# Six-term bf16 attention stacks: the rows of each stack numbered by dimension first and by term second

## The chip, the cores and the metric

The kernel runs on one core of a Trainium2 chip. The metric is the device time of one execution in microseconds; the times of the kernel before are those of three runs. The profile is one execution taken by the hardware profiler; its lines name engines as PE (TensorE), PEld (TensorE's weight loads), DVE (VectorE), ACT (ScalarE), POOL (GpSimd) and SP (SyncE).

## The reference

One transformer block on 8 batches of 256 tokens with 256 features: cross attention with 16 heads of 16 dimensions, then a ternary linear layer on fake-quantised activations.

```python
q = split_heads(layernorm(x) @ Wq + bq)      # 16 heads of 16
k = split_heads(ctx @ Wk + bk)
v = split_heads(ctx @ Wv + bv)
attn = softmax(einsum('bhqd,bhkd->bhqk', q, k) * 16 ** -0.5)
x = x + einsum('bhqk,bhkd->bhqd', attn, v) (heads joined) @ Wo + bo
h = layernorm(x)
scale = max(act_scale, 1e-05)
h = clip(round(h / scale), -127, 127) * scale
x = x + h @ (ternary_weight - 1).T + bias
```

## The kernel before

The scores are computed on TensorE in bf16, with near-float32 accuracy, from *stacks*. A float32 q or k is split into three bf16 parts (hi, mid, lo; `parts["q"]`, printed as `qp` in the trace, and `parts["k"]`, printed as `kp`). Each part is a tile of 128 partitions by 512 elements of bf16, 1 KB a partition: the 16 dimensions of 16 heads, 8 partitions to a dimension. A term of the product q·k is one part of q times one part of k. Since the contraction runs over partitions, one matmul sums several terms at once when the parts stand under each other: a stack has 16 partitions for each term, and for each partition 16 heads by 256 tokens, 8 KB.

There are two kinds of stack. The *small* stacks `qsm` and `ksm` hold three terms in partitions 64 to 111 (partitions 0 to 63 are zeros); `scores` (line 880) multiplies them to get rough scores, of which VectorE takes the row maximum (`row_max`, line 669, tile `negmax`). The *whole* stacks `qst` and `kst` hold six terms in partitions 0 to 95, and in partitions 96 and 97 the shift by the maximum against ones; `shifted_scores` (line 896) multiplies them to get the transposed scores that ScalarE exponentiates (line 592).

Parts get into stacks by copies from SBUF to SBUF on SP's DMA queue, one copy of 128 KB for each term: in `small_stack` three for q and three for k, in `whole_stack` six for q and six for k, so 18 in each batch and 144 in all. The source of a copy is the whole part tile, 128 partitions of 1 KB; its destination is 16 partitions of 8 KB. Which 16 is said by `block_rows(t, first)`: for term t the partitions from `first + 16 t` to `first + 16 t + 15`.

All engines work through one software pipeline over the batches, written as `iteration(i)` with 16 steps s: the shifted scores and the exponentials are of batch i, the small scores of batch `new` = i + 1, the projections and the parts of batch `prep` = i + 2, and the end of the attention and the ternary layer of batches `last` = i − 1 and `fed` = i − 2. Batches in the middle run in a loop of the program. Each engine's order is the order of the code. SP issues in one iteration: the context of a later batch, six copies of `qst` for `new`, two shift rows, six copies of `kst`, three of `qsm` for `prep` (two as soon as the hi part is there, one after the mid part, which GpSimd makes), two shift rows, three of `ksm`, and the store of the output. At step 0 TensorE waits for all six small copies before it starts the small scores of the next batch; in its order of work everything of the iteration stands behind that wait:

```python
pe.wait_ge(small_in[new.par], 2 * SMALL * 16 * (new.half + 1))
...
scores(new, s // GROUP, s % GROUP, HEADS * new.n + s)
```

The same place for the whole stacks is the wait on `stacks_in` ahead of `shifted_scores` at step 0. The first two batches run ahead of the loop, directly behind the loads of the inputs.

Of the kernel before, what the change touches and what calls it, by code (L numbers as in the profile page):

```python
# [47 lines left out]
HD = DIM // HEADS  # L48
# [6 lines left out]
TERMS = 6  # L55
# [4 lines left out]
SMALL = 3  # L60
ZERO_ROWS = P // 2
# [26 lines left out]
def wait(engine, sem, value):  # L88

    if not isinstance(value, int) or value > 0:  # L90
        engine.wait_ge(sem, value)
# [60 lines left out]
def schedule(engine, iteration):  # L152

    n = FIRST
    while n <= LAST:
        if n == LOOP[0]:
            with engine.Fori(LOOP[0] // 2, LOOP[1] // 2) as half:
                iteration(Batch(half, 0))
                iteration(Batch(half, 1))
            n = LOOP[1]  # L160
        else:
            iteration(Batch(n // 2, n % 2))
            n += 1


def build(nc, x, ctxT, wq, bq, wk, bk, wv, bv, wo, bo, wfT, bf, act_scale, out):
    with ExitStack() as stack_:
        def sb(name, shape, dt=F32):
            return stack_.enter_context(nc.sbuf_tensor(name, shape, dt))
# [7 lines left out]
        def sem(name):  # L177
            return stack_.enter_context(nc.semaphore(name))
# [34 lines left out]
        parts = {n: [[sb(f"{n}p{i}_{par}", [P, DT * SEQ], BF16) for i in range(3)] for par in range(2)] for n in "qk"}  # L213
# [54 lines left out]
        stacks_in, small_in = ([sem(f"{w}_in{par}") for par in range(2)] for w in ("stacks", "small"))  # L268
# [25 lines left out]
        def over_partitions(v):  # L294

            return bass.AP(v.tensor, v.offset, [[0, P], [1, v.shape[0]]])
# [3 lines left out]
        @block.sync  # L300
        def _(sp):
            def weights(dst, src):
                return sp.dma_start(dst[:], src.rearrange("(t p) n -> p t n", p=P))

            sp.dma_start(x_s[:, 0], x_d[:, 0]).then_inc(x0_in, 16)
            sp.dma_start(ctx_s[0][:], ctx_d[:, :, 0]).then_inc(ctx_in[0], 16)
            weights(wk_s, wk).then_inc(wk_in, 16)
            sp.dma_start(bk_s[:], bk).then_inc(wk_in, 16)
            weights(wq_s, wq).then_inc(wq_in, 16)
            sp.dma_start(bq_s[:], bq).then_inc(wq_in, 16)  # L310
            sp.dma_start(x_s[:, 1], x_d[:, 1]).then_inc(x1_in, 16)
            sp.dma_start(ctx_s[1][:], ctx_d[:, :, 1]).then_inc(ctx_in[1], 16)
            weights(wv_s, wv).then_inc(wv_in, 16)
            sp.dma_start(bv_s[:], bv).then_inc(wv_in, 16)


            sp.dma_start(x_s[:, 2:BATCHES], x_d[:, 2:BATCHES]).then_inc(x_in, 16)
            weights(wo_s, wo).then_inc(late_in, 16)
            weights(wf_i, wfT).then_inc(late_in, 16)
            sp.dma_start(bo_s[:], over_partitions(bo)).then_inc(late_in, 16)  # L320
            sp.dma_start(bf_s[:], over_partitions(bf)).then_inc(late_in, 16)
            sp.dma_start(scale_in[:], over_partitions(act_scale)).then_inc(late_in, 16)

            def block_rows(t, first=0):
                return slice(first + t * HD, first + (t + 1) * HD)

            def small_stack(name, dst, order, part, b):

                sp.wait_ge(*((hi_made[name], b.n + 1), (mid_made[name], b.n + 1))[part])
                for t in [t for t in range(SMALL) if order[t] == part]:
                    sp.dma_start(dst[b.par][block_rows(t, ZERO_ROWS), :, :], parts[name][b.par][part][:]).then_inc(small_in[b.par], 16)  # L333

            def whole_stack(name, dst, order, b):

                wait(sp, t_done, HEADS * (b.n - 1))
                for t in sorted(range(TERMS), key=lambda t: order[t]):
                    if order[t] == 2 and 2 not in order[:t]:
                        sp.wait_ge(lo_made[name], b.n + 1)  # L340
                    sp.dma_start(dst[b.par][block_rows(t), :, :], parts[name][b.par][order[t]][:]).then_inc(stacks_in[b.par], 16)

            def shift_rows(b, g):
                sp.wait_ge(shift_made, TURNS * b.n + g + 1)
                heads = slice(g * TURN, (g + 1) * TURN)
                sp.dma_start(qst[b.par][CORE:CORE + 1, heads, :], shift_hi[:, g, :]).then_inc(shift_in[g], 16)  # L346
                sp.dma_start(qst[b.par][CORE + 1:CORE + 2, heads, :], shift_lo[:, g, :]).then_inc(shift_in[g], 16)  # L347

            def iteration(i):
                new, last, prep, fed = i + 1, i + -1, i + 2, i + -2  # L350
                if i.exists() and prep.exists():

                    sp.wait_ge(ctx_t_made, i.n + 1)
                    sp.dma_start(ctx_s[i.par][:], ctx_d[:, :, prep.n]).then_inc(ctx_in[i.par], 16)
                if new.exists():
                    whole_stack("q", qst, Q_PARTS, new)
                if i.exists():
                    shift_rows(i, 1)
                if new.exists():
                    whole_stack("k", kst, K_PARTS, new)  # L360
                if prep.exists():
                    small_stack("q", qsm, Q_PARTS, 0, prep)
                    small_stack("q", qsm, Q_PARTS, 1, prep)
                if new.exists():
                    shift_rows(new, 0)
                if prep.exists():
                    small_stack("k", ksm, K_PARTS, 0, prep)
                    small_stack("k", ksm, K_PARTS, 1, prep)
                if fed.exists():
                    if isinstance(fed.n, int) and fed.n == BATCHES - 1:  # L370
                        for s in range(ST):
                            sp.wait_ge(out_made, ST * fed.n + s + 1)
                            sp.dma_start(out_d[:, fed.n, s], x_s[:, fed.n, s]).then_inc(stored, 16)
                    else:
                        sp.wait_ge(out_made, ST * (fed.n + 1))
                        sp.dma_start(out_d[:, fed.n], x_s[:, fed.n]).then_inc(stored, 16)

            schedule(sp, iteration)
            sp.wait_ge(stored, 16 * (BATCHES - 1 + ST))
# [693 lines left out]
```

## Time and profile before

| | us |
|---|---|
| median of 3 runs | 233.84 |
| the three runs | 233.84, 235.65, 232.49 |
| span of the profiled execution, first to last instruction | 231.9 |
| PE busy in it | 195.9 (84%) |
| DVE busy in it | 170.6 (74%) |
| ACT busy in it | 132.2 (57%) |
| POOL busy in it | 116.7 (50%) |

The page gives for the profiled execution the span alone. The three times include what lies around a span, and stand 0.6 to 3.8 us above it, the median 1.9 us. Busy shares are averages over stages; what waits for what is read from the chain of work that ended last and from the idle time in front of single instructions. "PEclk" is TensorE's granted clock as a share of 2.4 GHz. A DMA share is the mean busy share of the core's 16 DMA engines; it can pass 1, as packets of one engine overlap.

### The profile page before, as it was taken

How to read it: one execution, taken by the hardware profiler on the slowest of the kernel's cores; microseconds unless marked ns; L12 is line 12 of the kernel's file. 1: busy time of each engine (PE TensorE's matmuls, PEld its weight loads, DVE VectorE, ACT ScalarE, POOL GpSimd, SP SyncE). 2: the span in 40 equal slices, each digit the busy share in tenths (PEclk: the TensorE clock that was granted, in tenths of full speed). 3: DMA queues.
4: the chain of work that ended last, by engine and by line, in shares of the span. 5: the costliest groups of instructions: out<-in, count | busy, mean ns of one | idle time of the engine just before them, and what ended most of it. 6: DMA issues, size and time to landing. Idle time of an engine off the chain costs nothing.

```text
span 231.9 us, 5240 instructions
## 1 busy us (share of the span) xinstructions
PE 195.9 (84%) x1663; PEld 138.3 (60%) x1667; DVE 170.6 (74%) x409; ACT 132.2 (57%) x283; POOL 116.7 (50%) x125
## 2 busy tenths in 40 slices
PE   7763985799589996999799959998999779888881
PEld 2531763667347774787577837865778556546540
DVE  5881778367938685798799966988999598654583
ACT  2621331487419862886499627864986568686111
POOL 7758259125632486448654855386548612340530
PEclk9998599799959997999999988999999999999998
DMA  6999996969992969596689495977987585100111
GB/s 176 337 269 130 133 132 105 143 93 126 123 137 42 130 105 153 69 131 106 153 138 115 98 180 76 133 112 164 130 108 116 130 131 67 45 1 3 45 45 45
DMA packets 29954, 27.11 MB, mean 117 GB/s; under 512 B 3568, under 2 KB 29936, under 8 KB 29936
## 3 DMA queue, kind: packets, MB, share of 16 engines
q1 hardware_dynamic: 29936, 26.89, 72.6%
q8 instruction: 10, 0.16, 0.4%
q14 instruction: 8, 0.07, 0.2%
HBM read 5.77 MB, written 2.10 MB: 34 GB/s over the span
## 4 chain that ended last, share of the span: by engine, by line
PE 36%; DVE 18%; DMA 17%; SPq 12%; issue 8%; ACT 5%; POOL 3%; DVEq 0%; ACTq 0%; POOLq 0%
DMA ksm<-kp 14%; SPq L333 8%; PE ps_m L908 8%; PE ps_s L880 6%; PE ps_m L840 6%; PE ps_t L896 6%; DVE negmax L669 5%; PE ps_m L830 4%; PE ps_m L926 3%; SPq L346 2%; SPq L347 2%; DMA bk_s<-in_bk 2%; PE ps_m L868 2%; DVE z L701 1%; POOL qp L423 1%
## 5 line engine op out<-in xcount | busy, mean ns | idle before, releaser
L669 DVE TENSOR_REDUCE negmax<-ps_s 128x2 f32<-128x512 f32 x128 | 85.2, 684 | 35.6 <-PE ps_s L880 35.0
L592 ACT ACTIVATE probs<-ps_t 128x512 f32<-128x512 f32 x128 | 74.2, 592 | 44.7 <-PE ps_t L896 44.4
L880 PE MATMUL ps_s<-ksm,qsm 112*128 112x256 bf16 x256 | 51.7, 288 | 17.9 <-DMA ksm<-kp 14.0
L896 PE MATMUL ps_t<-qst,kst 98*128 98x256 bf16 x256 | 50.9, 282 | 3.0 <-DMA qst<-shift_lo 2.4
L880 PEld LDWEIGHTS ps_s<-ksm,qsm 112*128 112x128 bf16 x256 | 25.0, 102 | 26.1 <-issue 13.8
L908 PE MATMUL ps_m<-probs,vx 128*32 128x256 f32 x512 | 35.5, 396 | 1.2 <-ACT probs L592 1.1
L896 PEld LDWEIGHTS ps_t<-qst,kst 98*128 98x128 bf16 x256 | 19.9, 100 | 21.5 <-issue 11.8
L418 POOL TENSOR_TENSOR rstd<-ve,half_neg 128x2 f32<-128x2 f32 x16 | 11.1, 696 | 35.3 <-DVE ve L609 35.3
L439 POOL TENSOR_TENSOR ctx_t<-ctx_s,ctx_cut 128x512 fp32r<-128x512 f32 x8 | 10.2, 1277 | 26.2 <-DVE ctx_cut L624 26.2
L445 POOL TENSOR_TENSOR onT_t<-onT,onT_cut 128x512 fp32r<-128x512 f32 x7 | 9.4, 1338 | 27.3 <-DVE onT_cut L624 27.3
L908 PEld LDWEIGHTS ps_m<-probs,vx 128*32 128x32 f32 x512 | 13.8, 110 | 14.0 <-issue 8.3
L812 PE MATMUL ps_t<-zero 128*128 128x512 bf16 x57 | 15.4, 413 | 1.5 <-POOL zero L383 1.3
L830 PE MATMUL ps_m<-xnT,wq_s 128*128 128x256 f32 x64 | 16.5, 382 | 0.1
L516 ACT ACTIVATE oT<-ps_m 128x256 f32<-128x256 f32 x32 | 12.1, 378 | 7.1 <-PE ps_m L908 7.1
L423 POOL TENSOR_TENSOR kp<-kf,kp 128x512 bf16<-128x512 f32 x8 | 9.4, 1175 | 9.6 <-DVE kp L656 9.6
L523 ACT ACTIVATE xn<-x_s,nmr,rstd 128x256 f32<-128x256 f32 (+1 forms) x16 | 8.6, 587 | 7.8 <-DVE nmr L620 7.8
L423 POOL TENSOR_TENSOR qp<-qf,qp 128x512 bf16<-128x512 f32 x8 | 9.3, 1158 | 7.1 <-DVE qp L656 7.1
L830 PEld LDWEIGHTS ps_m<-xnT,wq_s 128*128 128x128 f32 x64 | 11.0, 190 | 2.1 <-ACT xnT L544 1.0
L467 POOL TENSOR_TENSOR xbo<-x_s,attn_bias 128x256 f32<-128x256 f32 x16 | 11.5, 739 | 0.0
L459 POOL TENSOR_TENSOR x2b<-x,bf_s 128x256 f32<-128x256 f32 x16 | 11.3, 729 | 0.1
L812 PEld LDWEIGHTS ps_t<-zero 128*128 128x128 bf16 x60 | 5.9, 104 | 8.3 <-issue 2.6
L840 PE MATMUL ps_m<-wv_h,ctx_h 128*128 128x256 f32 x32 | 9.2, 374 | 1.9 <-ACT wv_h L528 1.9
(105 smaller groups left out, 360.4 us busy)
## 6 DMA issues: line engine op xcount, KB each, us to landing
qst<-qp SPq DMA_DIRECT2D x48, 128.0 KB, 5.1
kst<-kp SPq DMA_DIRECT2D x48, 128.0 KB, 4.9
qsm<-qp SPq DMA_DIRECT2D x24, 128.0 KB, 4.3
ksm<-kp SPq DMA_DIRECT2D x24, 128.0 KB, 4.1
ctx_s<-in_ctxT SPq DMA_DIRECT2D x8, 256.0 KB, 4.0
out<-x_s SPq DMA_DIRECT2D x7, 256.0 KB, 2.2
x_s<-in_x SPq DMA_DIRECT2D x1, 1536.0 KB, 7.9
x_s<-in_x SPq DMA_DIRECT2D x2, 256.0 KB, 3.3
```

Source lines behind the costliest of these rows:

```text
L333: sp.dma_start(dst[b.par][block_rows(t, ZERO_ROWS), :, :], parts[name][b.par][part][:]).then_inc(small_in[b.par], 16)
L423: nc.gpsimd.tensor_tensor(parts[name][b.par][1][:], full[name][:], parts[name][b.par][0][:], op=ALU.subtract).then_inc(mid_made[name], 1)
L467: nc.gpsimd.tensor_tensor(xbo[:, s], x_s[:, last.n, s], attn_bias[:], op=ALU.add).then_inc(xbo_made, 1)
L516: nc.scalar.activation(oT[b.par][:, g, :], ps[f"pv{g}"][:, 0:SEQ], ACT.Copy).then_inc(oT_made, 1)
L592: nc.scalar.activation(probs[:, s % RING, :], ps_t[s % 2][:].rearrange("p k q -> p (k q)"), ACT.Exp, scale=SCALE).then_inc(exp_done, 1)
L669: nc.vector.tensor_reduce(negmax[:, h // TURN, s, h % TURN:h % TURN + 2], scored[:], axis=AX.X, op=ALU.max, negate=True).then_inc(s_read, 1)
L812: nc.tensor.matmul(dst, zero[:, 0:P], zero[:], start=True, stop=True)
L830: last = nc.tensor.matmul(ps[name][:, m * SEQ:(m + 1) * SEQ], w[:, d, m * P:(m + 1) * P], src[:, d, :], start=d == 0, stop=d == DT - 1)
L840: last = nc.tensor.matmul(dst, l, r, start=n == 0, stop=n == len(pairs) - 1)
L880: last = nc.tensor.matmul(ps_s[filled_bank][:, j, :], qsm[b.par][0:SMALL_ROWS, h, s * P:(s + 1) * P], ksm[b.par][0:SMALL_ROWS, h, :], star ...
L896: last = nc.tensor.matmul(ps_t[h % 2][:, k, :], kst[b.par][0:STACK, h, k * P:(k + 1) * P], qst[b.par][0:STACK, h, :], start=True, stop=True)
L908: last = nc.tensor.matmul(ps[f"pv{g}"][32 * j:32 * j + 32, 0:SEQ], vx[b.par][:, k, h, :], probs[:, h % RING, k * SEQ:(k + 1) * SEQ], start ...
```

## The change

The rows of every stack are numbered by dimension first and by term second. Term t of a whole stack, which had the 16 neighbouring partitions 16 t to 16 t + 15, now has every sixth partition: t, t + 6, ... t + 90. Term t of a small stack, which had 16 neighbouring ones from 64 + 16 t, now has every third: 64 + t, 67 + t, ... 109 + t. q and k stacks are numbered alike, so each matmul sums the same products in another order of partitions. The number of copies, their order, their sources, their bytes, their waits and every instruction of the other engines are as they were; the two shift rows keep partitions 96 and 97.

```diff
-            def block_rows(t, first=0):
-                return slice(first + t * HD, first + (t + 1) * HD)
+            def term_rows(t, terms, first=0):
+
+                return slice(first + t, first + terms * HD, terms)
...
-                    sp.dma_start(dst[b.par][block_rows(t, ZERO_ROWS), :, :], parts[name][b.par][part][:]).then_inc(small_in[b.par], 16)
+                    sp.dma_start(dst[b.par][term_rows(t, SMALL, ZERO_ROWS), :, :], parts[name][b.par][part][:]).then_inc(small_in[b.par], 16)
...
-                    sp.dma_start(dst[b.par][block_rows(t), :, :], parts[name][b.par][order[t]][:]).then_inc(stacks_in[b.par], 16)
+                    sp.dma_start(dst[b.par][term_rows(t, TERMS), :, :], parts[name][b.par][order[t]][:]).then_inc(stacks_in[b.par], 16)
```

## Rows read from the trace of the kernel before

**Rows 1.** The page, DMA queues: packets, MB, share of 16 engines' span

```profile
q1 hardware_dynamic: 29936, 26.89, 72.6%
```

**Rows 2.** The page, the chain that ended last, by line

```profile
DMA ksm<-kp 14%; SPq L333 8%; PE ps_m L908 8%; PE ps_s L880 6%; PE ps_m L840 6%; PE ps_t L896 6%; DVE negmax L669 5%; PE ps_m L830 4%; PE ps_m L926 3%; SPq L346 2%; SPq L347 2%; DMA bk_s<-in_bk 2%; PE ps_m L868 2%; DVE z L701 1%; POOL qp L423 1%
```

**Rows 3.** The chain in order of time, its DMA pieces: start us, us, what

```profile
15.93 7.06 DMA ksm<-kp
...
58.57 6.22 DMA ksm<-kp
...
85.36 3.52 DMA ksm<-kp
...
108.48 4.14 DMA ksm<-kp
...
131.83 4.11 DMA ksm<-kp
...
154.97 4.20 DMA ksm<-kp
...
177.06 4.26 DMA ksm<-kp
```

**Rows 4.** PE in order of time around step 0: start, us, line, [idle before <-releaser]

```profile
23.13 1.01 PE L880 MATMUL ps_s<-ksm,qsm 112*128 112x256 bf16 x4 [3.88 <-DMA ksm<-kp]
...
41.85 0.38 PE L880 MATMUL ps_s<-ksm,qsm 112*128 112x256 bf16 x2 [2.31 <-issue]
...
62.45 0.46 PE L896 MATMUL ps_t<-qst,kst 98*128 98x256 bf16 x2 [1.83 <-DMA qst<-shift_lo]
64.84 0.61 PE L880 MATMUL ps_s<-ksm,qsm 112*128 112x256 bf16 x2 [1.93 <-DMA ksm<-kp]
...
89.00 0.39 PE L880 MATMUL ps_s<-ksm,qsm 112*128 112x256 bf16 x2 [1.97 <-DMA ksm<-kp]
...
112.74 0.39 PE L880 MATMUL ps_s<-ksm,qsm 112*128 112x256 bf16 x2 [1.50 <-DMA ksm<-kp]
...
136.06 0.39 PE L880 MATMUL ps_s<-ksm,qsm 112*128 112x256 bf16 x2 [2.41 <-DMA ksm<-kp]
...
159.29 0.39 PE L880 MATMUL ps_s<-ksm,qsm 112*128 112x256 bf16 x2 [1.08 <-DMA ksm<-kp]
...
181.36 0.39 PE L880 MATMUL ps_s<-ksm,qsm 112*128 112x256 bf16 x2 [1.22 <-DMA ksm<-kp]
```

**Rows 5.** Busy time by stretch: loads alone, then small stacks, then stacks

```profile
9.00:12.00 3.00, 3.00 (x21) 2.43 (x20) 2.46 (x3) 1.29 (x3) 2.94 (x2) 1.00 1.09 362
...
18.00:21.00 3.00, 1.25 (x6) 0.39 (x4) 1.10 (x1) 1.09 (x2) 2.86 (x3) 1.00 1.16 113
...
24.00:27.00 3.00, 3.00 (x16) 2.59 (x16) 2.13 (x4) 0.66 (x2) 0.00 (x0) 0.50 1.14 137
```

**Rows 6.** DMA in 144 to 154 us, 40 slices of 0.25 us

```profile
GB/s 0 0 115 225 180 168 238 148 131 111 102 98 127 152 111 115 111 152 127 102 103 160 127 106 90 86 184 139 107 127 148 115 107 66 45 193 193 78 54 0
```

**Rows 7.** SP in order of time, 147 to 163 us: start, us, issues

```profile
153.65 1.92 SPq L333 DMA_DIRECT2D ksm<-kp  x3
```

**Rows 8.** Line 333, the copies into the small stacks

```profile
DMA to landing us min/median/max: 3.3/4.1/7.1
```

**Rows 9.** Five cycles: us, PE, PEld, DVE, ACT, POOL busy, PEclk, DMA, GB/s

```profile
64.80:88.90 24.10, 22.16 (x192) 16.07 (x192) 16.61 (x36) 15.85 (x35) 12.11 (x12) 0.90 0.77 106
88.90:112.60 23.70, 22.23 (x200) 16.65 (x200) 19.06 (x49) 16.07 (x35) 13.11 (x14) 0.93 0.80 107
112.60:136.00 23.40, 20.79 (x200) 15.76 (x200) 20.11 (x50) 16.07 (x35) 14.29 (x15) 1.00 0.76 133
136.00:159.20 23.20, 22.16 (x200) 16.87 (x200) 18.60 (x45) 16.15 (x35) 13.02 (x13) 0.93 0.77 113
159.20:181.30 22.10, 20.73 (x200) 15.68 (x200) 19.45 (x47) 16.08 (x35) 13.60 (x14) 1.00 0.83 134
```

**Rows 10.** DVE in order of time, 157 to 163 us

```profile
159.72 0.69 DVE L669 TENSOR_REDUCE negmax<-ps_s 128x2 f32<-128x512 f32 x1
```

**Rows 11.** The page, DMA issues: KB each, median us to landing

```profile
out<-x_s SPq DMA_DIRECT2D x2, 128.0 KB, 1.8
```

## The prediction

> **What bounds the kernel now.** I began with the page's queues and chain. SP's queue keeps the 16 DMA engines busy for 72.6% of the span although it moves only 26.89 MB [rows 1], and the largest single entry of the chain is a transfer inside the chip, the copies into `ksm` with 14%, with SP's issues of them as the second, 8% [rows 2]. TensorE's lines come behind it, the largest with 8%. So this is a kernel that waits for copies once in each cycle. The chain in order of time shows it seven times: the last `ksm` copy is issued, and 3.52 to 7.06 us later TensorE goes on [rows 3]. Third, TensorE's own order of time tells how much of this is idle: in front of the first small scores of a batch it sat idle 3.88, 2.31, 1.93, 1.97, 1.50, 2.41, 1.08 and 1.22 us, and 1.83 us more at 62.45 for a shift row that stood behind copies in the queue [rows 4]. That is 18.1 us; the 2.31 is labelled "issue", but the code there waits for the same six copies, so I count it in.
>
> Then the question is why copies are slow. With loads in the queue, the engines were full (share 1.09) and moved 362 GB/s; with small stacks in it they were just as full (1.16) and moved 113; with stacks of both kinds 137 [rows 5]. The engines are thus not short of work but are held up inside a copy. The load's pieces go to all 128 partitions, the copy's to 16 neighbouring ones. The rows of 0.25 us show more: when a burst of copies meets an empty queue, it starts at 225, 180, 168 and 238 GB/s and sinks to about 100 to 130 after a microsecond and a half [rows 6]. So reading the parts can go at some 200 GB/s at least, and something behind the reads, the writes, stops up. Reading SBUF at a higher rate is also seen in the stores of the output, where 128 KB land in 1.8 us [rows 11], against at least 3.3 us for a copy of the same size [rows 8].
>
> **The change part by part.** It alters only where the bytes of the 144 copies land. Number, order, issue and waits of all instructions stay, and the matmuls contract over the same number of partitions. I cost these at nothing, with one exception, the issue time, which is a rival below.
>
> *One copy.* A copy is 131 kB. In a full queue, at 113 and 137 GB/s [rows 5], it takes 1.16 and 0.96 us; I take the mean, 125 GB/s and 1.05 us. After the change its 16 rows lie spread over 46 to 91 partitions. The trace has no such copy, so I bound it: at best the rate of the loads, 362 GB/s, 0.36 us; at worst a rate as now. I see no way in which spread rows write more slowly than neighbouring ones, but the trace excludes none, so 113 GB/s and 0.11 us lost is the other end. I take 190 GB/s, 0.69 us, nearest to the burst's first slices [rows 6], because the read side there is what the change doesn't touch, and because SP issues three copies in 1.92 us, one in 0.64 [rows 7], which caps a burst at 205 GB/s anyway. That saves 0.36 us a copy.
>
> The Trainium skill, SBUF — State Buffer, section "Door 1: The DMA port swizzle", says that DMA reaches SBUF by 16 ports which follow from the partition's number, so that partitions 0 to 15 reach four ports and about 109 GB/s. The 113 GB/s of the small stacks agree. By its formula every sixth of 96 rows puts at most two on a port, every third of rows 64 to 111 up to three and on eight ports only; from its 27.2 GB/s a port I estimate 0.6 us for a whole-stack copy and 0.9 us for a small one. By that the small copies, which are the ones waited for, save 0.15 us each in place of 0.36, and the sum of landings below would be some 6 us in place of 10.
>
> *The landings on the path.* (a) First batch: six copies one behind another from a queue full of loads, 7.06 us from the last issue to landing [rows 3]: 6 × 0.36 = 2.2 us. (b) The wait at 41.85: three `ksm` copies back to back, which I put like (d), 0.9 us. (c) The landing of 6.22 us at 58.57 [rows 3]: here the copies of `kst` and `qsm` were still in the engines. At 0.69 us a copy they drain as fast as SP issues them, so this becomes a landing of the later kind: 4.2 − 0.9 = 3.3, a gain of 2.9, and with it goes most of the 1.83 us for the shift row. (d) Four landings of 4.11 to 4.26 us [rows 3], the last of three copies issued back to back: 3 × 0.36 = 1.1, but these bursts begin in a queue that is nearly empty and so partly at the fast rate; 0.9 each, 3.6. (e) The 3.52 at 85.36 [rows 3] is a copy issued alone: 0.4. Sum 2.2 + 0.9 + 2.9 + 3.6 + 0.4 = 10.0 us. At the fast end (0.69 us saved a copy) the sum is limited by the idle time itself, 18.1; at the slow end it is a loss of 1 to 3.
>
> *TensorE's clock.* Cycles have the granted clock 0.90, 0.93 and 0.93 where the waits were 3.76 in two parts, 1.97 and 2.41 us, and 1.00 where they were 1.50 and 1.08 [rows 4, 9]; in the stretch from 24 to 27 us, behind the wait of 3.88, it stands at 0.50 throughout, the lower of its two levels, 1.2 GHz [rows 5]. The three cycles with a fall took 24.1, 23.7 and 23.2 us, mean 23.7; the two without 23.4 and 22.1, mean 22.75 [rows 9]. A fall costs about 0.9 us here. If each wait shrinks by 0.4 to 2.9, four of the five falls should go (the waits of 1.97 and 2.41 come to about 1.5, which the clock stood through at 112.74): 3.6 us. Bounds: nothing, and 5 × 0.9 = 4.5.
>
> *What is late next.* VectorE. It is busy 18.6 to 20.1 us of a full loop cycle of 22.1 to 23.7 [rows 9], and at 159.72 it begins the first maximum of a batch with no idle time ahead of it, 0.4 us after the scores were begun [rows 10, 4]: there earlier scores find it still in the statistics of a later batch. I take 0.4 us off each of the five cycles, 2.0. SP is no bound while an issue stays at 0.64: 18 copies are 11.5 us of a cycle. The whole stacks land earlier too, but no wait of the chain from 64 us on is for them, so that is worth nothing more. From 182 us on only one batch of whole stacks is copied, and the last 40 us have no copies; they stay.
>
> Sum: 10.0 + 3.6 − 2.0 = 11.6 us. Against the profiled span, 231.9, this gives 220.3; the median stands 1.9 above that span, so 233.84 − 11.6 = 222.2.
>
> **The rivals.**
>
> *The landing is latency, not rate.* If a copy's time is set by what an engine needs for one 1 KB piece from SBUF to SBUF, wherever it goes, nothing changes: 233.8. For it: even the fastest landing is 3.3 us [rows 8], so most of a landing is not transfer. A rule of the same kind is in the Trainium skill, DMA: Bandwidth & Descriptors, section "Anatomy of one DMA", stated for transfers that GpSimd issues: about 2 us of each are fixed and the rest goes by bytes; by that, as an estimate, 1.3 us of the shortest landing and 2.2 of the usual one could go at most. Against it: the fast first slices of a burst [rows 6], and 113 GB/s with full engines [rows 5]. A milder form is the read side stopping up soon after the writes are freed: 0.1 to 0.15 us saved a copy, a third of the sum, 230.
>
> *VectorE or the chain's other parts take it all back.* The landing gets shorter but cycles stay near 22.1, the best one now: (24.1 + 23.7 + 23.4 + 23.2 + 22.1) − 5 × 22.1 = 6.0 us, and 3 of the start: 225. It is inside my range.
>
> *SP's issues get longer, and the kernel slower.* If rows with a step cost SP more to issue than neighbours, the price falls on the path directly: behind the mid part of q stand one `qsm` and three `ksm` copies in SP's order. Four of them are on the chain in each of eight cycles. With 0.2 us more an issue this is 0.8 us a cycle and eats the gain of (d); with 0.5 it is 2 × 8 = 16 us lost against 10 won, and 18 × 0.5 = 9 us more on SP bring it to 20 to 24 us a cycle, the cycle's length: about 240. Against it: the copy's shape is the same, 16 rows of 8 KB, with only another step from row to row. That the rows would not be spread at all is excluded: the step is in the instruction's destination.
>
> **How the numbers follow.** Chances: the forecast's case, with VectorE's variant of it, 0.76; no or little effect 0.17; longer issues 0.07. Within the forecast's case the time lies between 214 (the fast end of the copies: 18 us of idle gone and the falls, less VectorE's 2 to 3) and 229 (half of the landings, no clock). The range has to hold 8 in 10, so it takes some of the second case in: 214 to 232. About 2% is what a measurement of this kernel can tell from no change; that is below 229.2 for faster and above 238.5 for slower: 0.76, 0.17 and 0.07.
>
> **What would show it.** Right: in the changed profile the stretch with small stacks behind the loads moves 150 to 210 GB/s with full engines, queue 1's share falls from 72.6% to 50 to 60%, the landings of the chain's `ksm` copies are 3.2 to 3.5 us in place of 4.1 to 4.3 and none above 5.5, TensorE's idle time ahead of the small scores sums to 7 to 10 us, four of the five stretches at the lower clock are gone, and SP's issues stay at 0.6 us. Wrong: the same GB/s at a share of 1.1 (the cause of the slow copies is not where they land), landings shorter with cycles as long (VectorE, or SP's order, was the bound), or issues longer than 0.8 us.

## The result and the profile after

| | before | after |
|---|---|---|
| median, us | 233.17 (4 runs, 231.68 to 235.65) | 215.45 (4 runs, 214.15 to 217.72) |
| ratio, 95% interval | 1 | 0.9236 (0.9176 to 0.9296) |
| profiled span, us | 231.9 | 213.7 |
| time of that execution, us | not given | 215.5 |

The change takes 17.7 us off the median and 18.2 off the profiled span; 11.6 were forecast. Ratios, here and below, are of fast runs alone; medians are of all runs, slower executions included.

The page, which answers to [rows 1, 2]: first the queue, then the head of the chain by line, then the DMA issues of the stacks with KB each and the median time to landing.

```profile
q1 hardware_dynamic: 29936, 26.89, 47.6%
...
PE ps_m L909 12%; PE ps_m L841 11%; PE ps_t L897 10%; PE ps_s L881 10%; DMA ksm<-kp 6%; PE ps_m L831 6%; DVE negmax L670 5%; PE ps_m L927 4%; SPq L334 3%; PE ps_m L869 2%; DMA bk_s<-in_bk 2%; ACT xn L524 2%; ACT probs L593 2%; PE ps_m L919 1%; DVE z L702 1%
...
qst<-qp SPq DMA_DIRECT2D x48, 128.0 KB, 2.8
kst<-kp SPq DMA_DIRECT2D x48, 128.0 KB, 2.4
qsm<-qp SPq DMA_DIRECT2D x24, 128.0 KB, 3.0
ksm<-kp SPq DMA_DIRECT2D x24, 128.0 KB, 3.2
```

The copies into the small stacks by their line, as [rows 8]:

```profile
DMA to landing us min/median/max: 2.6/3.2/6.2
```

Packets and bytes are the same to the last one, and the time that they hold an engine fell from 72.6% to 47.6% of a span that is itself shorter. TensorE's lines now lead the chain, and `ksm` is fifth with 6%. The chain's `ksm` pieces are three in place of seven [rows 3]:

```profile
16.14 6.20 DMA ksm<-kp
...
76.10 3.06 DMA ksm<-kp
...
97.04 3.24 DMA ksm<-kp
```

TensorE in order of time around step 0, as [rows 4]. From 121 us on no idle time stands ahead of the first small scores:

```profile
22.47 1.01 PE L881 MATMUL ps_s<-ksm,qsm 112*128 112x256 bf16 x4 [3.00 <-DMA ksm<-kp]
...
38.95 0.38 PE L881 MATMUL ps_s<-ksm,qsm 112*128 112x256 bf16 x2 [1.29 <-issue]
...
57.91 0.28 PE L881 MATMUL ps_s<-ksm,qsm 112*128 112x256 bf16 x1 [0.96 <-DMA ksm<-kp]
...
79.28 0.39 PE L881 MATMUL ps_s<-ksm,qsm 112*128 112x256 bf16 x2 [0.89 <-DMA ksm<-kp]
...
100.40 0.39 PE L881 MATMUL ps_s<-ksm,qsm 112*128 112x256 bf16 x2 [0.25 <-DMA ksm<-kp]
...
121.28 0.39 PE L881 MATMUL ps_s<-ksm,qsm 112*128 112x256 bf16 x2
```

The 18.1 us of waits have become 3.00 + 1.29 + 0.96 + 0.89 + 0.25 = 6.4. Busy time by stretch (us, PE, PEld, DVE, ACT, POOL, PEclk, DMA share, GB/s), first two that answer to [rows 5], then cycles as in [rows 9]:

```profile
18.00:21.00 3.00, 1.47 (x7) 0.48 (x5) 1.10 (x1) 1.09 (x2) 2.86 (x4) 1.00 1.14 156
...
24.00:27.00 3.00, 2.99 (x18) 2.06 (x17) 2.13 (x5) 1.20 (x4) 0.00 (x0) 0.71 1.09 227
...
79.20:100.30 21.10, 20.76 (x200) 15.76 (x200) 19.00 (x46) 15.50 (x35) 13.24 (x14) 1.00 0.42 115
100.30:121.20 20.90, 20.68 (x200) 15.68 (x200) 18.78 (x50) 16.05 (x35) 13.89 (x15) 1.00 0.50 140
121.20:142.10 20.90, 20.77 (x201) 15.76 (x200) 19.07 (x50) 16.07 (x35) 13.69 (x15) 1.00 0.49 139
```

With full engines, small stacks behind the loads go at 156 GB/s in place of 113, whole stacks at 227 in place of 137 for a mixture. The three cycles shown take 20.9 to 21.1 us, and all five 20.9 to 21.4 by the starts of the scores, in place of 22.1 to 24.1; the granted clock is 1.00 in each.

Where the 18.2 us went is read from the starts of the first small scores of a batch, here and in [rows 4], before against after. To the first: 23.13 us against 22.47, a gain of 0.7. From the first to the third: 41.7 against 35.4, 6.3. From the third to the eighth, five cycles: 116.5 against 105.2 (57.91 to 163.09), 11.3. From there to the end: 50.5 against 50.6, nothing.

### The profile page after: what moved, and what is told of

Its sections match the earlier page's. It is cut to its first block, busy times and chain, and to the rows that moved or that the text cites. A ratio compares the mean times of both kernels' runs of the same rounds, so it can differ in the third digit from the quotient of the medians.

```text
span 213.7 us, 5244 instructions
## 1 busy us (share of the span) xinstructions
PE 189.5 (89%) x1667; PEld 133.4 (62%) x1667; DVE 169.1 (79%) x409; ACT 132.2 (62%) x283; POOL 116.8 (55%) x125
## 3 DMA queue, kind: packets, MB, share of 16 engines
q1 hardware_dynamic: 29936, 26.89, 47.6%
## 4 chain that ended last, share of the span: by engine, by line
PE 58%; DVE 17%; DMA 8%; ACT 6%; SPq 5%; issue 5%; DVEq 0%; ACTq 0%
PE ps_m L909 12%; PE ps_m L841 11%; PE ps_t L897 10%; PE ps_s L881 10%; DMA ksm<-kp 6%; PE ps_m L831 6%; DVE negmax L670 5%; PE ps_m L927 4%; SPq L334 3%; PE ps_m L869 2%; DMA bk_s<-in_bk 2%; ACT xn L524 2%; ACT probs L593 2%; PE ps_m L919 1%; DVE z L702 1%
## 5 line engine op out<-in xcount | busy, mean ns | idle before, releaser
L670 DVE TENSOR_REDUCE negmax<-ps_s 128x2 f32<-128x512 f32 x128 | 85.0, 684 | 18.8 <-PE ps_s L881 18.4
L881 PE MATMUL ps_s<-ksm,qsm 112*128 112x256 bf16 x256 | 49.6, 278 | 8.2 <-DMA ksm<-kp 5.1
L897 PE MATMUL ps_t<-qst,kst 98*128 98x256 bf16 x256 | 49.4, 275 | 1.0 <-ACT probs L593 1.0
L909 PE MATMUL ps_m<-probs,vx 128*32 128x256 f32 x512 | 34.3, 385 | 1.2 <-ACT probs L593 1.1
L881 PEld LDWEIGHTS ps_s<-ksm,qsm 112*128 112x128 bf16 x256 | 24.0, 99 | 15.8 <-issue 6.4
L897 PEld LDWEIGHTS ps_t<-qst,kst 98*128 98x128 bf16 x256 | 19.3, 98 | 18.2 <-issue 8.2
L813 PE MATMUL ps_t<-zero 128*128 128x512 bf16 x60 | 16.2, 419 | 1.3 <-POOL zero L384 1.3
L460 POOL TENSOR_TENSOR x2b<-x,bf_s 128x256 f32<-128x256 f32 x16 | 11.3, 728 | 0.1
L686 DVE TENSOR_TENSOR x<-ps_m,xbo 128x512 f32<-128x512 f32 x8 | 5.5, 692 | 6.3 <-PE ps_m L841 4.4
```

The costliest lines, as they stand in the source:

```text
L670: nc.vector.tensor_reduce(negmax[:, h // TURN, s, h % TURN:h % TURN + 2], scored[:], axis=AX.X, op=ALU.max, negate=True).then_inc(s_read, 1)
L813: nc.tensor.matmul(dst, zero[:, 0:P], zero[:], start=True, stop=True)
L881: last = nc.tensor.matmul(ps_s[filled_bank][:, j, :], qsm[b.par][0:SMALL_ROWS, h, s * P:(s + 1) * P], ksm[b.par][0:SMALL_ROWS, h, :], star ...
L897: last = nc.tensor.matmul(ps_t[h % 2][:, k, :], kst[b.par][0:STACK, h, k * P:(k + 1) * P], qst[b.par][0:STACK, h, :], start=True, stop=True)
L909: last = nc.tensor.matmul(ps[f"pv{g}"][32 * j:32 * j + 32, 0:SEQ], vx[b.par][:, k, h, :], probs[:, h % RING, k * SEQ:(k + 1) * SEQ], start ...
```

## The experiments

Theory: a copy is held up by how many of its 16 destination rows share a way into SBUF. Rivals: the distance of the rows; a fixed latency. A second question is which part of the gain comes from which copies, and which from TensorE's clock; a third, what bounds the cycles now.

**The copies alone** (`copy_bench`). The kernel's work is left out, and single copies run, each waited for:

```python
def every(step):
    return slice(0, step * (HD - 1) + 1, step)
for n in (1, 2, 3, 4, 5, 6, 8):
    alone(to[n][every(n), :], part[:])       # 128 x 1 KB -> 16 x 8 KB
for n in (1, 2, 3, 6):
    alone(big[n][every(n), :], wide[:])      # 128 x 2 KB -> 16 x 16 KB
alone(near[every(6), :], rows[:])            # 16 neighbouring rows x 8 KB -> 16 x 8 KB
```

> The block is left out: only copies run, each alone in an idle queue, a part tile of 128 partitions by 1 KB into 16 rows of 8 KB with a step of 1, 2, 3, 4, 5, 6 or 8 rows; then the same with 2 KB and 16 KB for steps 1, 2, 3 and 6; then a source of 16 neighbouring rows of 8 KB into every sixth row. The output is zeros. Theory of rows (what counts is how many of the 16 destination rows share a way into SBUF): the Trainium skill, SBUF — State Buffer, section Door 1, gives 4 rows to a port for step 1, up to 3 for step 3 and 2 for steps 2, 4, 5, 6 and 8, so as an estimate at 27.2 GB/s a port 1.2, 0.9 and 0.6 us; the landing of step 1 should then be 0.6 us longer than that of steps 2, 4, 5, 6, 8, step 3 in the middle although its rows are further apart than those of step 2, and 256 KB should take 1.2, 0.6, 0.9 and 0.6 us longer than 128 KB. Rival, distance: the further apart the rows the faster, step 2 between steps 1 and 3, step 8 the best. Rival, latency of a piece: all landings within 0.1 us, about 2.8 to 3.3. The source of 16 neighbouring rows: about 0.6 us longer than the 128-partition source if reads are held up in the same way.

The DMA issues of that run, KB each and median us to landing; the last letter of a name is the step, `a` for 1 to `h` for 8:

```profile
biga<-wide SPq DMA_DIRECT2D x6, 256.0 KB, 4.1
bigb<-wide SPq DMA_DIRECT2D x6, 256.0 KB, 3.1
bigc<-wide SPq DMA_DIRECT2D x6, 256.0 KB, 3.7
bigf<-wide SPq DMA_DIRECT2D x6, 256.0 KB, 3.0
toa<-part SPq DMA_DIRECT2D x6, 128.0 KB, 3.0
tob<-part SPq DMA_DIRECT2D x6, 128.0 KB, 2.4
toc<-part SPq DMA_DIRECT2D x6, 128.0 KB, 2.6
tod<-part SPq DMA_DIRECT2D x6, 128.0 KB, 2.3
toe<-part SPq DMA_DIRECT2D x6, 128.0 KB, 2.2
tof<-part SPq DMA_DIRECT2D x6, 128.0 KB, 2.2
toh<-part SPq DMA_DIRECT2D x6, 128.0 KB, 2.3
near<-rows SPq DMA_DIRECT2D x6, 128.0 KB, 2.9
```

Both rivals fall. Landings into the seven layouts differ by up to 0.8 us with the same source and the same bytes, so it is no fixed latency. And every third row (2.6, and 3.7 for 256 KB) is slower than every second (2.4 and 3.1) although its rows lie further apart, so it is not the distance. The order is the one that the Trainium skill's port map gives (SBUF — State Buffer, section "Door 1: The DMA port swizzle"): four rows to a port, then up to three, then two. Sizes fit less well: 128 KB more cost 1.1, 0.7, 1.1 and 0.8 us for steps 1, 2, 3 and 6, where the estimate from that page's rate of a port is 1.2, 0.6, 0.9 and 0.6. A source of 16 neighbouring rows costs 0.7 us more than one of 128 partitions (`near`, 2.9 against 2.2). That reads are held up by rows isn't shown by it: the trace has this copy in 16 packets of 8 KB in place of 128 of 1 KB, so the size of the pieces can be the cause as well.

**One half of the change.** `whole_only` and `small_only` spread the rows of the whole or of the small stacks alone:

```diff
 whole_only:  dst[b.par][term_rows(t, SMALL, ZERO_ROWS), :, :]  ->  dst[b.par][block_rows(t, ZERO_ROWS), :, :]
 small_only:  dst[b.par][term_rows(t, TERMS), :, :]             ->  dst[b.par][block_rows(t), :, :]
```

> Only the whole stacks have spread rows, the small stacks 16 neighbouring ones as before. If most of the gain comes from the 12 whole copies of a cycle no longer standing in the queue (nor holding up SP's issues), some 60 to 70% of the 17.7 us stays: about 221 us, with the landings of the last ksm copy at about 3.9 us. If it comes from the small copies themselves, which alone are waited for: 228 to 231.

> Only the small stacks have spread rows, the whole stacks blocks of 16 as before. Theory that the whole copies' queue is most of it: 226 to 230 us, and the long landing of the third batch (6.2 us) stays above 5. Theory that the small copies are it: 217 to 220.

Measured: 226.67 us, ratio 0.9746 (0.9665 to 0.9826), and 225.28 us, 0.9643 (0.9528 to 0.9758), against 233.83 before. Neither half is "most of it", and neither time lies in a range that was expected. By the ratios they give 2.5% and 3.6% where both together give 7.6%; what is missing from the sum is hardly clear of the intervals. What each does is seen in `whole_only`, TensorE around step 0, then two of its cycles:

```profile
108.14 0.39 PE L884 MATMUL ps_s<-ksm,qsm 112*128 112x256 bf16 x2 [1.27 <-DMA ksm<-kp]
...
130.26 0.39 PE L884 MATMUL ps_s<-ksm,qsm 112*128 112x256 bf16 x2 [1.26 <-DMA ksm<-kp]
```

```profile
108.10:130.20 22.10, 20.75 (x200) 15.69 (x200) 20.08 (x50) 16.08 (x35) 13.61 (x14) 1.00 0.56 132
130.20:152.40 22.20, 20.77 (x200) 15.75 (x201) 19.98 (x50) 16.09 (x35) 13.59 (x14) 1.00 0.54 131
```

The landings of the last `ksm` copy are the old ones, 4.22 to 4.24 us in the chain, and so each of these cycles keeps a wait of about 1.26 us. But from the fourth batch on every cycle is like the next, 22.1 to 22.2 us, with the clock at 1.00 (the cycle before them, behind a wait of 1.85, has 0.93). With the old whole copies the waits were uneven, 1.08 to 2.41, and a lower clock stood behind the longest two. The small stacks' rows then take off the even 1.2 us a cycle that is left, 22.1 to 20.9. In `small_only` the third batch's landing is 5.07 us in place of 6.22, and the later waits shrink from batch to batch:

```profile
84.84 0.39 PE L884 MATMUL ps_s<-ksm,qsm 112*128 112x256 bf16 x2 [1.42 <-DMA ksm<-kp]
...
128.73 0.39 PE L884 MATMUL ps_s<-ksm,qsm 112*128 112x256 bf16 x2 [0.95 <-DMA ksm<-kp]
```

By the starts of the scores the five cycles take 116.5 us before, 111.4 with the whole stacks alone, 108.8 with the small ones alone and 105.2 with both. The five waits at their ends sum to 8.2, 6.4, 3.7 and 1.1 us.

**Another step for the whole stacks** (`whole_step2`).

```diff
+            def whole_rows(t):
+                first = t // 2 * 2 * HD + t % 2
+                return slice(first, first + 2 * (HD - 1) + 1, 2)
-                    sp.dma_start(dst[b.par][term_rows(t, TERMS), :, :], ...
+                    sp.dma_start(dst[b.par][whole_rows(t), :, :], ...
```

> The changed kernel, but with the whole stacks' terms in pairs, each pair interleaved in 32 rows, so that a copy fills every second row and not every sixth. Theory of rows that share a way: two of 16 share one for either step, so it is as fast as the changed kernel, 215 to 217 us, with landings of the whole copies of 2.3 to 2.9 us. Rival, distance: landings between those of neighbouring and of every sixth row, 3.5 to 4, and 219 to 224 us.

Measured: 216.24 us, 0.9230 (0.9124 to 0.9335), the changed kernel's ratio; the landings of the whole copies have medians of 3.1 us (`qst`, a little above the 2.9 expected) and 2.4 (`kst`), beside 2.8 and 2.4 with every sixth row. Every second row does nearly what every sixth does, as it should if ways are shared and not distances.

**TensorE's clock** (`busy_waits`), on the kernel before:

```diff
+                            if last.exists():
+                                free("pv3", i)
+                                stay_fast(6, ps["pv3"][:])
                             pe.wait_ge(small_in[new.par], 2 * SMALL * 16 * (new.half + 1))
-                                stay_fast(7, ps["pv0"][:])
+                                stay_fast(14, ps["pv0"][:])
-{... (FIRST, 15): 10, ...}
+{... (FIRST, 15): 24, ...}
```

> The kernel before (neighbouring rows), with TensorE kept at work in its waits by products with a zero tile: six ahead of the wait for the small stacks in the batches where these have a neighbour before them (about 1.3 us at the full clock), seven more ahead of the second batch's, fourteen more ahead of the first's. The waits for the copies stay as they are. Theory of the clock (the five stretches at 1.2 GHz cost about 1.2 us of a cycle each, as the cycles of the trace before and after say): most stretches at the lower clock go and the kernel is 3 to 6 us faster than the one before, 228 to 230. Rival (the wait hides what the lower clock costs, or the copies set the cycle whatever TensorE does): 232 to 234.

Measured: 229.36 us against 234.18, 0.9747 (0.9650 to 0.9844). Products that compute nothing make the kernel before 4.8 us faster by the medians, 1.6 to 3.5% by the interval, with its slow copies and more work for TensorE. Two of its cycles:

```profile
65.40:88.40 23.00, 21.50 (x198) 15.65 (x199) 16.66 (x37) 15.86 (x35) 12.23 (x12) 1.00 0.96 116
88.40:110.50 22.10, 21.93 (x205) 16.32 (x206) 19.81 (x48) 16.08 (x35) 12.90 (x13) 1.00 0.65 107
```

All five cycles are at 1.00 and together 111.7 us in place of 116.5. The trace before has three falls in them, so by this a fall costs 1.6 us, not 0.9, as far as nothing else differs between the two executions. TensorE's busy time says nearly the same: for the same 200 products it is 22.16 and 22.23 us in cycles with a fall and 20.73 and 20.79 in those without [rows 9], about 1.4 us.

**What bounds the cycles now** (`fewer_products`, and `changed_again` beside it):

```diff
-            pairs = [(l(d), r(d)) for l, r in ((lh, rh), (lt, rh), (lh, rt)) for d in range(DT)]
+            pairs = [(l(d), r(d)) for l, r in ((lh, rh), (lt, rh)) for d in range(DT)]
```

> The changed kernel, but the split products for k, v and the output projection leave out their third pair (the head of one side by the rest of the other), 12 of 36 matmuls a cycle, which is about 1.4 us of TensorE a cycle, or some 10 us over seven cycles; the result is less exact. VectorE's, ScalarE's and the copies' work is the same. If TensorE's work is what bounds the cycles after the change: 7 to 10 us less than the changed kernel, 206 to 209. If VectorE is (the prediction's last term): less than 3 us less, above 212.

> The changed kernel itself, for a comparison on the same chip as the others of this call: ratio to the kernel before 0.92 to 0.93, cycles of 20.9 us with TensorE busy for 20.7 of it, no stretch at the lower clock from 30 us on.

Measured: the changed kernel 216.32 us, 0.9238 (0.9180 to 0.9297), in cycles of 21.1 to 21.3 us this time; with fewer products 215.38 us, 0.9199 (0.9129 to 0.9270), no difference that the intervals tell. I had expected 7 to 10 us, since TensorE is busy for 20.7 of 20.9 us; the time is the one that the rival, VectorE as the bound, gave. In the kernel with fewer products the largest line of the chain is `ksm<-kp` again, and the chain runs over many engines, where TensorE has 58% of it in the changed kernel. Its engines in the chain, then TensorE around step 0:

```profile
PE 39%; DVE 20%; DMA 13%; issue 9%; ACT 8%; SPq 8%; POOL 2%; DVEq 0%; ACTq 0%; POOLq 0%
...
100.32 0.39 PE L881 MATMUL ps_s<-ksm,qsm 112*128 112x256 bf16 x2 [1.35 <-DMA ksm<-kp]
...
143.54 0.39 PE L881 MATMUL ps_s<-ksm,qsm 112*128 112x256 bf16 x2 [1.25 <-DMA ksm<-kp]
```

And one cycle by its busy times:

```profile
79.40:100.30 20.90, 19.35 (x188) 14.35 (x188) 19.30 (x47) 15.82 (x35) 12.77 (x14) 1.00 0.39 107
```

TensorE's work is 1.4 us shorter and its wait for `ksm` is 1.1 to 1.3 us longer. The other cycles take 20.8 to 22.0 us, the longest of them at a clock of 0.92, so a fall of the clock took back a little as well. The reading that fits both kernels is that the cycle of the changed one has two floors at nearly one height: TensorE's work, and the round from one batch's scores by way of q, its parts, SP and the landing to the next batch's scores. VectorE works on that round and is busy for 18.6 to 20.1 us of these cycles, so its part in it isn't separated.

**Every sixth row for the small stacks too** (`small_step6`): their terms lie among zero rows in partitions 0 to 95, and SP waits for these zeros ahead of the first copies.

```diff
-ZERO_ROWS = P // 2
-SMALL_ROWS = ZERO_ROWS + SMALL * HD
+ZERO_ROWS = CORE
+SMALL_ROWS = CORE
-dst[b.par][term_rows(t, SMALL, ZERO_ROWS), :, :]
+dst[b.par][term_rows(t, TERMS), :, :]
```

> The changed kernel, and the small stacks too have every sixth row: their three terms lie among zero rows in partitions 0 to 95, which are zeroed as a whole beforehand; the products are of 96 rows in place of 112. SP waits for the zeros ahead of the first copies. From the copies measured alone (2.2 us to landing for every sixth row, 2.6 for every third), the last ksm copy lands in about 2.7 to 2.8 us in place of 3.2, and the first scores start up to 1 us earlier. What is left of waits for ksm in the changed kernel is 3.00, 1.29, 0.96, 0.89 and 0.25 us; if the landing sets them, 1.5 to 2.5 us faster than the changed kernel (ratio to the kernel before about 0.915), if TensorE's work alone sets the time by now, no more than 0.5.

Measured: 211.06 us, 0.9019 (0.8961 to 0.9077), the fastest kernel with all products; 5.3 us under `changed_again`, twice what I expected. The small copies land in 2.4 us at the median, where 2.7 to 2.8 were expected for the last one, and after the first scores of all TensorE never waits for `ksm`. With no such wait its cycles are 20.7 us, so TensorE's work is a floor there. Between the two profiled executions the gain is 7.4 us: 3.0 up to the first scores, 2.4 from there to the third batch's, 2.0 in the five cycles. Most of it is thus in the start, and the first of these parts varies: the same copies in `step6_fewer` give a start at 21.81 us and not 20.09. The start of the first scores, then a cycle by its busy times:

```profile
20.09 0.60 PE L884 MATMUL ps_s<-ksm,qsm 96*128 96x256 bf16 x4 [0.29 <-DMA ksm<-kp]
```

```profile
95.10:115.80 20.70, 20.58 (x203) 15.76 (x201) 19.30 (x50) 16.10 (x35) 13.69 (x15) 1.00 0.50 142
```

**Bursts alone, and both floors lowered** (`burst_bench`, `step6_fewer`). The first repeats a burst of six copies in the three layouts, the second is `small_step6` with the edit of `fewer_products`.

> The block is left out and the output is zeros: only bursts of six copies run, as three for q and three for k at the head of the program, into an idle queue, each burst waited for: into rows 64 to 111 in blocks of 16, into rows 64 to 111 with every third row, into rows 0 to 95 with every sixth row (three of the six terms). If the first batch's small stacks came hardly earlier in the changed kernel because copies to every third row of 48 stop up a queue nearly like blocks, bursts take about 8 us in blocks (six at 1.05 us and 1.9 us around them), 6.5 to 7 with every third row and 5.5 with every sixth (six issues of 0.63 and a landing of 2.2 to 2.4). Rival (the loads ahead of them in the queue are the cause, and not the rows): every third and every sixth row within 0.4 us of each other.

> The small stacks at every sixth row as in the run before, and the third pair of the split products left out, so that the result is less exact and TensorE has 12 matmuls a cycle less. Theory of two floors at nearly the same height, TensorE's work of 20.6 us a cycle and the round from one batch's scores over q, its parts, SP and the landing to the next batch's scores: with a landing 0.8 us shorter than in the changed kernel the round takes about 20.0 to 20.2 us, so cycles become 20.0 to 20.3 and the kernel is 2 to 4 us faster than with every sixth row alone, 207 to 209. Rival (VectorE or another engine holds the cycle at 20.7 by itself): no change, 210.5 to 212. Second rival (the round was never a floor, only TensorE): cycles of 19.3 us, below 205.

The bursts, in order of time on SP:

```profile
26.87 1.85 SPq L51 DMA_DIRECT2D blockq<-part  x3
...
35.60 1.84 SPq L51 DMA_DIRECT2D thirdq<-part  x3
...
42.97 1.84 SPq L51 DMA_DIRECT2D sixthq<-part  x3
...
48.50 1.85 SPq L51 DMA_DIRECT2D blockq<-part  x3
```

From one burst's first issue to the next burst's it takes 8.7 us in blocks, 7.4 with every third row, 5.5 with every sixth. So in a burst every third row wins 0.23 us a copy and every sixth 0.53. Every third and every sixth differ without any loads in the queue, so the rows are a cause by themselves. With every sixth row the landings in the burst, 2.4 us, are nearly those of single copies, so SP's issues alone seem to hold it.

`step6_fewer`: 209.14 us, 0.8981 (0.8861 to 0.9100), which doesn't part from `small_step6`. Its cycles from the fourth batch on are 20.1, 20.9, 20.0 and 19.8 us by the starts of the scores. Three of four lie below the 20.7 us of `small_step6` and none near 19.3, the length if TensorE alone were the floor; so there is a second floor beside TensorE's, and in this execution it came down when the landing did. That it is the round alone, shorter by the whole 0.8 us of landing, isn't shown: `negmax` of VectorE has become the largest line of its chain, 10.5%, and a clear gain in time is missing.

## Why the prediction was right, and which terms were not

The mechanism, the direction and the range were right: neighbouring rows held the engines, the landings got shorter, most of the idle time ahead of the small scores went, and most of the lower clock with it. Of the signs named, the 156 GB/s, the four stretches at the lower clock and SP's usual issue of 0.6 us came as said; the queue's share (47.6%), the idle time (6.4 us) and one landing (3.06) fell below what was named, and one landing of 6.20 stayed above 5.5.

The sum came to 11.6 where 18.2 were measured on the span. The idle time fell from 18.1 to 6.4 us, 11.7 where 10.0 were forecast. The remaining 6.5 is about what four falls of 1.6 us cost, where the clock was put at 3.6. And the 2.0 that VectorE was to take back it didn't take. The start, up to the third batch's scores, was forecast at 6.9 us ((a), (b), (c) and one fall) and measured at 7.0; the five cycles at 4.7 and 11.3. Term by term:

- *One copy*, 1.05 to 0.69 us for all 144. Alone, every sixth row lands 0.8 us sooner than a block, every third 0.4. For the small stacks, the ones waited for, the 0.36 was about right, and somewhat high in a burst (0.23). For the whole ones it was too little. Here the sentence from the Trainium skill (SBUF — State Buffer, section "Door 1: The DMA port swizzle") was nearer to the truth in telling the two apart, though its sum of landings, 6 us, was further off than 10.
- *(a) The head*, 2.2 us: 0.7 measured. Other runs with every third row start the first scores at 23.11, 23.41, 23.58 and 24.34 us, those with blocks at 23.13, 24.09 and 24.20, so the gain is within what executions vary by. The burst alone wins 1.4 us; what the loads in front of it do isn't separated. With every sixth row it is 20.09 and 21.81. That the start came out at 7.0 in all, with this term too large, is in part luck.
- *(b) and (c)*, 0.9 and 2.9 us: the waits went from 2.31 to 1.29 and from 3.76 to 0.96. Right.
- *(d) and (e)*, 4.0 us over five cycles: the landings became shorter by 0.5 to 1.0 as forecast, but the waits went from 8.2 us to 1.1. The small stacks alone take off 4.5, near the forecast.
- *The whole copies from 64 us on*, put at nothing because no wait of the chain is for them: this step failed. Spread alone, they take 5.2 us off the five cycles and 1.8 off the waits in them, and 3.6 more off the cycles when the small ones are spread already. A wait of 2.41 us wasn't a landing alone. Before the waits of 1.97 and 2.41, SP took 3.18 and 3.26 us for three issues, in place of about 1.9:

```profile
82.78 3.18 SPq L333 DMA_DIRECT2D ksm<-kp  x3
...
125.65 3.26 SPq L333 DMA_DIRECT2D qsm<-qp  x3
```

  Of the 144 copies 8 took more than 1 us to issue in the kernel before, 6 in `small_only`, 2 in `whole_only` and 2 in the changed kernel. So whole copies with neighbouring rows go with held issues; one execution of each was counted, and how the one leads to the other isn't shown.
- *The clock*, 3.6 us: four of five stretches went, as forecast. The price was mis-sized: `busy_waits` gives 4.8 us for the three falls in the five cycles, 1.6 each, where 0.9 each was taken from a comparison of cycles that differed in their waits too.
- *VectorE takes back 2.0 us*: this step failed. No cycle shows it: VectorE's busy time is as before, 18.8 to 19.1 us, and fits into cycles of 20.9 to 21.1. What is late next is TensorE's own work, 20.7 us, and probably the round. The floor stood in [rows 9]: TensorE's busy time in the two cycles at clock 1.00 is 20.79 and 20.73. Five cycles down to 20.8 is 12.5 us less; 11.3 were measured.

Of the rivals, latency and longer issues are out: SP issues three `ksm` copies in 1.91 us, as before [rows 7], and the time fell by 7.6%. The variant in which cycles stop near 22.1 took the best cycle of the trace for a floor, and that cycle still had a wait of 1.22 in it.

## What to carry to other kernels

A copy into a few partitions should not put them side by side: the same bytes land up to 0.8 us sooner here with a step between the rows, and every second row gave the same kernel time as every sixth. Copies that nothing waits for count too, if they share a queue with those that are waited for. When a wait goes that stands once in every cycle, take as the floor the busiest engine's work in a cycle at the full clock, and look for a second floor in the round that the wait closes; don't take pieces off the cycle's length. TensorE, idle in a wait, can pay again in a lower clock behind it (1.4 to 1.6 us a fall here), and the price of that is best measured by keeping it busy with products that compute nothing.

## What the runs showed of the hardware that was not expected

- A copy from 16 neighbouring rows, in 16 packets of 8 KB, landed in 2.9 us, one from 128 partitions, in 128 packets of 1 KB, in 2.2. Whether rows or pieces make the difference is open.
- Single issues on SP sometimes take far longer than 0.6 us. In the kernel before it was 2.03 us for a `qsm` copy at 126.24 and 1.89 for a `ksm` copy at 83.44, both on the chain; in the changed kernel 1.28 at 74.78. With the whole stacks spread there were fewer, yet one of 2.15 us is left in `whole_step2`. What causes them was not tried.
